# Cross-attention on eight cores: tail row loads in two pieces each, and another order of the opening stages

## The diff under test

Each of the two loads of the tail's 61 rows becomes two, of 48 rows and of 13, and the semaphore's count follows. In the lists of stages, the tail's values `v 6` come ahead of the last full group `v 5`; the short key chunk `k1 3` stands further ahead on PE and DVE; `k1 2` stands behind `hh 0 0` on PE; and the other stages of the opening are permuted.

```diff
-        PE_ORDER = stages_of("""v 0, norms, v 1, t 0, q 0, v 2, t 1, q 1, v 3, first 0, t 2, v 4, t 3, v 5, first 1, t 4, v 6, k1 3, t 5, half 0, t 6,
-            first 2, k1 0, first 3, half 1, first 4, turn 0, k1 1, s 0, half 2, k1 2, hh 0 0, s 1, hl 0 0, hh 1 0, s 2, hh 0 1,
-            hl 1 0, s 3, hh 1 1, hl 0 1, hh 1 2, turn 1, hh 0 2, hl 0 2, next 0, lh 0 0, hl 1 2, hl 1 1, next 1, hh 0 3, hh 1 3,
-            hl 1 3, hl 0 3, lh 0 1, lh 0 2, next 2, lh 1 0, lh 1 2, lh 1 1, next 3""")
-        ACT_ORDER = stages_of("""hi 0, v 0, weights, hi 1, v 1, out_k 0, hi 2, q 0, q 1, v 2, hi 3, out_k 2, v 3, out_k 3, hi 4, hi 5, v 4, v 5, hi 6,
-            out_k 5, v 6, rows 1, out_k 6, k1 3, rows 3, k1 0, rows 2, rows 0, k1 1, e 0 0, k1 2, e 0 1, e 0 2, e 0 3, e 1 0,
-            e 1 1, e 1 2, read 0, e 1 3, read 1""")
-        DVE_ORDER = stages_of("""norms, lo_k 0, lo_k 1, out_k 1, lo_k 2, q 0, q 1, lo_k 3, first 1 0, first 0 0, lo_k 4, lo_k 5, out_k 4, first 0 1,
-            lo_k 6, first 1 1, first 0 2, first 0 3, parts 0, k1 0, turned 0, first 1 3, first 1 2, k1 3, rows 0, rows 3, k1 1,
-            k1 2, parts 1, rows 2, turned 1, lo 0 3, m 2 0, m 2 1, m 2 2, lo 1 1, m 2 3, parts 2""")
-        POOL_ORDER = stages_of("""squares, identity, const 1, const 2, const 3, const 4, scale 1, image, values 0, values 1, rows 1, lo 0 0, lo 0 1,
+        PE_ORDER = stages_of("""v 0, norms, v 1, t 0, q 0, v 2, q 1, t 1, v 3, t 2, first 0, v 4, v 6, t 3, v 5, t 4, first 1, k1 3, t 5, half 0,
+            first 2, t 6, k1 0, first 3, half 1, first 4, turn 0, k1 1, s 0, half 2, s 1, hh 0 0, k1 2, hl 0 0, hh 1 1, s 2,
+            hh 0 1, turn 1, hl 0 1, hh 1 0, hl 1 1, hh 1 2, s 3, hh 0 2, hl 0 2, next 0, lh 0 1, lh 0 0, lh 1 1, next 1, hh 0 3,
+            hh 1 3, hl 1 0, hl 0 3, hl 1 3, lh 0 2, next 2, hl 1 2, lh 1 2, lh 1 0, next 3""")
+        ACT_ORDER = stages_of("""hi 0, v 0, weights, hi 1, out_k 0, v 1, hi 2, q 0, out_k 1, q 1, hi 3, v 3, v 2, hi 4, hi 6, out_k 3, v 6, v 4, hi 5,
+            out_k 4, v 5, out_k 5, rows 1, k1 3, out_k 6, rows 3, k1 0, rows 2, rows 0, k1 1, e 0 0, e 0 1, k1 2, e 0 2, e 0 3,
+            e 1 0, e 1 1, read 0, e 1 2, read 1, e 1 3""")
+        DVE_ORDER = stages_of("""norms, lo_k 0, lo_k 1, lo_k 2, q 0, q 1, out_k 2, lo_k 3, first 1 0, first 0 0, lo_k 6, lo_k 4, lo_k 5, first 0 1,
+            first 1 1, first 0 2, first 0 3, k1 3, parts 0, k1 0, turned 0, first 1 3, first 1 2, rows 0, rows 2, parts 1, k1 2,
+            k1 1, rows 3, turned 1, lo 0 3, m 2 0, m 2 1, m 2 2, lo 1 1, m 2 3, parts 2""")
+        POOL_ORDER = stages_of("""squares, identity, const 1, const 2, const 3, const 4, image, values 0, scale 1, values 1, rows 1, lo 0 0, lo 0 1,
             lo 0 2, lo 1 0, values 2, lo 1 2, values 3""")
...
+        TAIL_PARTS = [slice(0, 48), slice(48, TAIL)]
...
-            for at in (0, 64):
-                sp.dma_start(c_rows[at:at + TAIL, NT - 1, :], ctx[T_TAIL:T, :]).then_inc(rows_in[3], 16)
+            for part in TAIL_PARTS:
+                for at in (0, 64):
+                    sp.dma_start(c_rows[at + part.start:at + part.stop, NT - 1, :], ctx[T_TAIL + part.start:T_TAIL + part.stop, :]
+                                 ).then_inc(rows_in[3], 16)
...
-                act.wait_ge(rows_in[h], 16 if h < 3 else 32)
+                act.wait_ge(rows_in[h], 16 if h < 3 else 32 * len(TAIL_PARTS))
```

## The computation

```python
q   = heads(hidden_states @ W_q)                       # 20 heads of 8 channels
k_t = heads(text_ehs @ W_k)                            # 1597 text tokens of 256 channels
v_t = heads(text_ehs @ W_v)
probs_t  = softmax(einsum('bhsd,bhtd->bhst', q, k_t) * attn_scale)
text_out = einsum('bhst,bhtd->bhsd', probs_t, v_t)
k_ip, v_ip = heads(ip_ehs @ W_k_ip), heads(ip_ehs @ W_v_ip)      # the last 4 tokens
qsem = l2norm(einsum('bhst,bte->bhse', probs_t, text_ehs))       # probabilities times the raw rows
sem  = einsum('bhse,bne->bhsn', qsem, l2norm(ip_ehs))
probs_ip = softmax(einsum('bhsd,bhnd->bhsn', q, k_ip) * attn_scale + 0.5 * sem) * spatial_mask
ip_out = einsum('bhsn,bhnd->bhsd', probs_ip, v_ip)
out = (text_out + ip_out) @ W_out + b_out + hidden_states
```

## Where the time went without the edit

| what | value |
|---|---|
| time, median of 3 runs | 146.81 us (146.74 to 162.39) |
| profiled execution, its own time | 145.48 us |
| its span, slowest core (core 7) | 143.7 us |
| spans of the eight cores | 140.8 to 143.7 us |
| PE busy (share of the span) | 134.2 us (93%) |
| ScalarE, VectorE, GpSimd busy | 90.3, 88.6, 70.1 us |
| moved by DMA | 6.35 MB |

### Profiler output for the unedited kernel

One profiled execution on the slowest core, in us unless ns is written; L12 is line 12 of the kernel. 1 busy time (PEld: TensorE's weight loads), 2 busy tenths in 40 slices (PEclk: granted clock), 3 DMA queues, 4 the chain that ended last, 5 costly groups with the idle time before them and its releaser, 6 DMA issues.

```text
span 143.7 us, 3200 instructions; the slowest of 8 cores (140.8 to 143.7 us)
## 1 busy us (share of the span) xinstructions
PE 134.2 (93%) x1262; PEld 103.1 (72%) x1262; DVE 88.6 (62%) x170; ACT 90.3 (63%) x190; POOL 70.1 (49%) x109
## 2 busy tenths in 40 slices
PE   7889995899779989999999999999999999999992
PEld 7878841467547767787787778778777888888760
DVE  0014793954884868885885867867777734072652
ACT  4055564976792986767867858849849755730250
POOL 8179198059647267564451650740920820837110
PEclk9999999599999999999999999999999999999997
DMA  4899710026470000000000000000000000000000
GB/s 104 179 244 281 264 44 23 5 48 169 122 210 8 5 0 2 5 0 0 5 0 0 0 5 0 0 5 0 0 5 0 0 7 0 0 0 5 0 2 23
DMA packets 6237, 6.35 MB, mean 44 GB/s; under 512 B 1587, under 2 KB 5630, under 8 KB 6222
## 3 DMA queue, kind: packets, MB, share of 16 engines
q1 hardware_dynamic: 5934, 5.86, 15.4%
q10 hardware_dynamic: 288, 0.28, 0.6%
HBM read 4.69 MB, written 0.08 MB: 33 GB/s over the span
## 4 chain that ended last, share of the span: by engine, by line
PE 71%; DMA 8%; SPq 7%; DVE 6%; ACT 4%; issue 2%; DVEq 0%
PE val_ps L1087 20%; PE val_ps L1088 18%; PE val_ps L1090 17%; DMA c_rows<-in_ctx 8%; PE sc_ps L1067 4%; SPq L397 3%; PE val_ps L1113 3%; DVE mx L764 3%; PE max_ps L929 2%; PE max_ps L1029 2%; SPq L408 2%; DVE p_hi L330 1%; ACT p_hi L625 1%; ACT p L629 1%; DVE p_lo L333 1%
## 5 line engine op out<-in xcount | busy, mean ns | idle before, releaser
L1087 PE MATMUL val_ps<-aug,p_hi 128*128 128x269 f16 (+1 forms) x234 | 64.6, 279 | 1.0 <-ACT val_ps L643 1.0
L1088 PE MATMUL val_ps<-aug,p_hi 128*128 128x269 f16 (+1 forms) x234 | 64.3, 278 | 0.0
L1090 PE MATMUL val_ps<-aug,p_lo 128*128 128x269 f16 x216 | 60.0, 278 | 0.0
L625 ACT ACTIVATE p_hi<-sc_ps 128x1024 f16<-128x1024 f32 (+1 forms) x40 | 34.8, 870 | 15.5 <-PE sc_ps L1067 15.5
L764 DVE TENSOR_REDUCE mx<-max_ps 128x2 f32<-128x1024 f32 (+1 forms) x26 | 30.0, 1153 | 13.7 <-PE max_ps L1029 8.8
L629 ACT ACTIVATE p<-sc_ps 128x1024 f32<-128x1024 f32 (+1 forms) x40 | 34.9, 872 | 0.0
L333 POOL TENSOR_TENSOR p_lo<-p,p_hi 128x1024 f16<-128x1024 f32 x13 | 28.1, 2161 | 9.3 <-ACT p L629 9.3
L493 POOL CAST aug<-v_rows 128x104 f16<-128x104 f32 (+1 forms) x21 | 9.3, 442 | 44.0 <-PE val_ps L1088 43.8
L1087 PEld LDWEIGHTS val_ps<-aug,p_hi 128*128 128x128 f16 (+1 forms) x234 | 22.8, 97 | 6.6 <-issue 1.1
L1088 PEld LDWEIGHTS val_ps<-aug,p_hi 128*128 128x128 f16 (+1 forms) x234 | 22.9, 98 | 3.5
L1090 PEld LDWEIGHTS val_ps<-aug,p_lo 128*128 128x128 f16 x216 | 21.1, 98 | 3.8
(11 more groups left out here) (149 smaller groups left out, 156.1 us busy)
## 6 DMA issues: line engine op xcount, KB each, us to landing
c_rows<-in_ctx SPq DMA_DIRECT2D x3, 512.0 KB, 8.8
cT_raw<-in_ctxT SPq DMA_DIRECT2D x5, 256.0 KB, 7.2
k_stack<-k_hi SPq DMA_DIRECT2D x8, 103.8 KB, 2.4
image_sb<-in_image SPq DMA_DIRECT2D x1, 536.5 KB, 4.6
k_stack<-k_lo SPq DMA_DIRECT2D x4, 103.8 KB, 2.5
cT_raw<-in_ctxT SPq DMA_DIRECT2D x2, 128.0 KB, 3.5
first_sb<-in_first ACTq DMA_DIRECT2D x1, 197.5 KB, 3.4
query_sb<-in_query SPq DMA_DIRECT2D x1, 180.0 KB, 6.1
```

Source lines behind the costliest of these rows:

```text
L625: nc.scalar.activation(p_hi[0:n, m % 2, :, s0:s0 + k, :].rearrange("p a s q -> p a (s q)"), src, ACT.Exp, bias=P_SHIFT, scale=S_SCALE).the ...
L1087: nc.tensor.matmul(acc, hi, x_hi, start=(s == 0), stop=False)
L1088: last = nc.tensor.matmul(acc, hi, x_lo, start=False, stop=(s == NT - 1))
L1090: nc.tensor.matmul(acc, p_lo[:, par, a, s, :], x_hi, start=False, stop=False)
```

## Forecast, written ahead of the run

PE is nearly always busy from 43 us, so only an earlier loop start counts, bound by the tail's second row load. Gains of 1.97 + 1.3 = 3.3 us, some given back, leave 3.0 net of 146.8: 143.8 us, range 142.5 to 145.7.

## On the chip

The kernel now needs 0.52% more time.

The changed kernel takes 147.60 us (median of 4 executions, 147.37 to 147.69) against 146.84 us before (median of 4). The ratio is 1.0052, 95% interval 1.0032 to 1.0071: half a per cent slower, where 143.8 us was predicted. One of the four executions of the kernel before was a slow one of 162.39 us, and the ratio leaves it out.

The account below looks back on a forecast made before the run.

Parts of the forecast that it names:

- The split loads take ScalarE's 2.60 us of waiting away: Opening: 48- and 13-row loads land well before ScalarE asks at 20.8 us, so its 2.60 us idle time goes.
- the share of 0.14: DMA share while only the tail's loads run, at 35 GB/s; read as about two of sixteen engines.
- TensorE's 1.97 us before the first scores go, and the four key products are back at full clock: Opening on PE: 1.97 us idle goes, and four key products fall from 3.56 to 2.2 us, some 1.3 more.
- the 3.3 of the sum: Gain on PE in the opening: 1.97 us of idle time plus 1.3 us of clock, before some is given back.
- The loads alone, then, are worth about 3 us: Opening: 3.0 us net of 146.8 expected from the change, with the reordering itself worth little.
- The reordering itself is worth little either way: Stage lists: the new orders alone were expected to gain or lose little; no figure was given.
- The net of 3.0 us: Whole kernel: the 3.3 us on PE less some given back in the opening, taken from 146.8 us.
- Without the idle time the clock holds: PE in the opening: without idling the granted clock, averaging 0.72, should hold, worth some 1.3 us.
- VectorE's low part of the tail holds the next maxima, and the stored keys their quad: Opening, give-back: VectorE's 2.16 us low part delays maxima; second quad's key rows must still be stored and land.
- the strongest rival: The 48-row load stays slow, or permuted lists stall PE and drop its clock: 147.0 us; within 2% had chance 0.44.

## Afterwards

### Why the prediction was wrong

The main cause of the measured outcome is a wait that the new lists made. VectorE's low part of key chunk 1 frees the accumulator, a bank of PSUM, in which the value products of the pair's second (odd) head begin. The new list has it behind two row splits and behind chunk 2, so it ended at 31.6 us though its input was there at 24.3. TensorE stood 4.14 us for it on the slowest core, and as long on each of the other seven, where it had not stood at all before. With that one 0.7 us instruction moved ahead and all else as changed, the kernel took 142.59 us instead of 147.60.

Point by point:

- *The split loads take ScalarE's 2.60 us of waiting away.* Right. The tail's cast started at 20.36 instead of 23.43 us, with no wait. Two readings under this step were off. By the chain of waits the transfer took its 11.50 us from 11.91, and not from the start of the issue at 10.93. And the share of 0.14, read as two engines at work on the tail alone, has the stores of the query rows in it, which ran in the same stretch.
- *TensorE's 1.97 us before the first scores go, and the four key products are back at full clock.* Right. The first scores came at 23.61 instead of 25.59, and the four products, two and two now, took 1.12 and 1.02 us instead of 3.56 together. Up to and with the first value products the same work was done 3.3 us earlier (27.05 instead of 30.34), which is the 3.3 of the sum.
- *The loads alone, then, are worth about 3 us.* The 2.0 measured is below that, and it hides two kinds of core. With the loads split and the old lists the kernel took 144.34 us against 146.38 before; its best execution took 140.56 against 144.86, 4.3 less. In the profiled execution seven cores began the loop at 37.7 to 38.3 us, 4.9 us or more ahead of the 43.17 of the slowest core before. On those seven a wait had gone that the sum had left out: before, VectorE's low part of the tail took 2.16 us on that slowest core, and TensorE stood 1.02 us for the maxima behind it; with the loads split it took 0.6 to 0.7 us and TensorE did not stand. On the eighth the collision told below gave nearly all of it back.
- *The reordering itself is worth little either way.* This is the step that failed. The sum had counted what was removed at ScalarE and took for granted that the lists would pass it on. The new lists alone, without the split, took 147.17 us, 0.8 more than before; with the split they took 147.60, also 0.8 more than the 146.84 beside it. So the split was worth 2.0 us in the old lists and nothing that can be told in the new ones, and the new lists cost 3.3 us once the load was early. The net of 3.0 us and the 143.8 us hung on that step.
- *Without the idle time the clock holds.* It moved instead. After standing 4.14 us TensorE had a granted clock of 0.76 from 28 to 34 us and 0.78 from 34 to 43, that is partly 1.2 GHz. The work from the end of the wait at 31.73 us to 38.05 took 6.3 us; the same groups take 3.4 us at 2.4 GHz in the kernel with the one stage moved (the last sixteen products 2.0 instead of 3.8). So the low clock cost about 2.9 us on top of the 4.1. Nor does an idle time of some 2 us always cost the clock: in the kernel before, four cores stood 1.7 to 2.9 us before the first scores and kept a clock of 1.00.
- *VectorE's low part of the tail holds the next maxima, and the stored keys their quad.* Neither showed up as the bound; the low part of the tail took 0.42 us, where 2.16 had been counted on. What bound was a stage that neither the sum nor the strongest rival had named, though the rival had the kind of it ("the permuted lists stall PE and drop its clock in another place", 147.0 us).

The second part of the cause is a collision. VectorE's two row splits took 5.62 us while GpSimd split rows and probabilities, and 2.34 us when GpSimd was held. That lengthened the queue in which chunk 1 stood. Its cure alone changed little: with GpSimd held back, in the changed lists, the kernel still took 146.59 us, because chunk 1 then waited behind chunk 2, which waited for ScalarE, and because GpSimd's held work came late for others; with chunk 1 and chunk 2 exchanged as well it took 142.96. And where chunk 1 stood ahead of the splits, they were still slow (5.01 us) and the kernel took 142.59. In the old lists the collision is a matter of tenths of a microsecond: with the loads split, a core on which GpSimd's split of the second rows began at 21.76 us had its loop at 37.7, one at 22.72 had it at 38.3, and one at 23.00 at 42.1. With GpSimd held there, no core was slow (at most 141.4 us in 32 spans, where six had been above 142), and the kernel took 142.19 us.

It could have been read before. In the old list chunk 1 stood ahead of chunk 2, and behind one large split and the tail's small one; the diff puts it behind both large splits and chunk 2, while TensorE's list still has the odd head's first product right behind the first head's second piece. A stage that frees a bank is priced by who opens that bank next, not by its own 0.7 us.

What stays open: how chunk 2's place and the collision share the wait, as no run exchanged chunk 1 and chunk 2 with GpSimd left alone. By the rows of the changed kernel that would have brought the low part forward from 30.95 to 30.35, an estimate of 0.6 us. Also how much of the rest of the new lists is of use. With the one stage moved their four executions lay within 142.44 and 142.71 us, and those of the old lists with the split between 140.56 and 144.85. No run tried the old lists with a cure for the collision that leaves GpSimd's work early; the one that held GpSimd back paid for it late in the opening, where TensorE waited 0.88 and 1.30 us for GpSimd.

### What to carry to other kernels

Where an engine works its list strictly in order, a wait that is removed moves the start of every later stage, and the gain is no more than the least slack behind it. So before counting it, look in each engine's list for the stages that free a buffer, and ask what stands ahead of them and who opens the buffer next. Where "issue" ends a long idle stretch, find the semaphore in the code: here it was a 0.7 us instruction behind 6.6 us of others. And on many cores the slowest one counts, so an order that is good on seven of eight is as slow as its bad case; compare the cores before a median.

### What the runs showed of the hardware

- **VectorE and GpSimd block each other on SBUF.** A split of 128x1024 with both inputs in SBUF took about 1.2 us on VectorE alone and 2.56 and 3.14 us beside GpSimd's subtractions, which take 2.12 us alone and of which two took 5.72 us here. The rows fit one engine waiting for the other: VectorE's first split, from 24.34, ended at 26.90, 1.1 us after the end of GpSimd's at 25.81. Where GpSimd began 1.2 us later on one core than on another, the first two splits went from 1.54 to 4.23 us. The low parts of the keys, which read one input from PSUM, took 0.68 us at 30.35, in the middle of GpSimd's 5.72 us, as they did alone. The Trainium skill, "SBUF — State Buffer", section "Who interferes with whom", states that a VectorE instruction with two SBUF inputs contends with a GpSimd instruction that reads SBUF, and that one with at most one SBUF input, outside the two-port modes, does not. The traces agree with both.
- **The two loads of 61 rows ended at the rate of one engine.** By the chain of waits the transfer took 11.50 us, to 23.41; the large row loads ran beside it at first (the DMA share was 1.01 from 14 to 16 us, and 0.14 from 18 to 20 us). From about 18 us on, between the short stores of query rows, the rate fell back to 22 to 24 GB/s again and again, a sixteenth of the 384 GB/s of the busiest slice of that trace: an estimate of one engine's share, not the two that the prediction took from the mean of 0.14. Both loads together, 122 KB, would take about 5.3 us at that rate, which is the time from 18 us on. As 48 and 13 rows all had landed by 20.36 us, and in the same stretch of that trace the rate fell to 0 between the stores. The transfers of the kernel before from 18 to 23.5 us, in 40 slices:

```profile
GB/s 52 52 35 56 39 22 22 62 47 22 22 34 64 34 22 22 183 41 22 82 28 62 34 24 28 30 22 24 24 30 22 64 37 30 22 37 56 23 11 0
```

The Trainium skill, "DMA: Bandwidth & Descriptors", section "Why a DMA increments its semaphore by 16 and not by 1", says that the number of engines is the largest up to 16 that divides the slowest dimension of both sides, and that the lowest-numbered are taken: one for 61, the same for both loads, 16 for 48 and 13 for 13. The trace agrees in the rate; which engine it was is not shown here.
- **A wait of TensorE cost the clock as well, on some cores and not on others.** In one execution of one kernel (loads split, old lists) the loop began at 37.7 us on a core that never stood and at 42.1 us on a core that stood 2.2 us and was granted 0.58 from 30 to 34 us: 4.4 us in all, of which some 0.5 was there before the wait and 2.2 is the wait itself, so that 1.7 is the clock's. The length of the wait did not decide it: in one execution of the kernel before, core 5 stood 2.88 us before its first scores and was granted 1.00 from 24 to 34 us, while core 1 stood 1.81 us and was granted 0.66 from 24 to 28 us. Cores 2, 4, 5 and 6, which kept the clock, began the loop at 40.4 to 41.0 us, the others at 42.7 to 43.2.
